# Block-diagonal keys built by DMA from the third group on, and a chunk's expert numbers loaded at once

## The diff under test

From group 2 on, SyncE issues 16 DMAs per group (4 in each of four steps `K`) that copy each head's 8 feature rows from the keys `kk` into `kbd`. The buffer's order of axes becomes head, sequence, column, so that a row of a copy is 4 x 64 floats, 1 KB. The zeros outside the blocks are those that the mask products of groups 0 and 1 leave; these two stay on GpSimd. The score matmul reads 8 pieces of 64 columns, 256 floats apart, and its first unit waits for all 16 copies. TensorE gets a register for each of the 53 tiles, and loads a chunk's numbers in one step, `E_reg`. All engines' order lists are new.

```diff
+KEARLY = 2
-        kbd = sb("kbd", [P, 2, BPG, HPR, SEQ])
+        kbd = sb("kbd", [P, 2, HPR, BPG, SEQ])
 ...
+                if name == "K":                                   # SyncE
+                    sp.wait_ge(kk_sb, at(i, 1, 1))
+                    wait(sp, s_ps, at(i - 1, UNITS, 0))
+                    for head in range(4 * n, 4 * n + 4):
+                        r, h = divmod(head, HPR)
+                        rows = slice(HALF * r + HD * h, HALF * r + HD * h + HD)
+                        sp.dma_start(kbd[rows, i % 2, h, :, :], kk[rows, i, 0, :].rearrange("p (n s) -> p n s", s=SEQ)
+                                     ).then_inc(kbd_in[i % 2], 16)
 ...
-                    pool.tensor_tensor(kbd[:, i % 2, n, :, :], spread(kk[:, i, 0, bass.ts(n, SEQ)].unsqueeze(1), 1, HPR),
-                                       headmask[:, :, :], ALU.mult).then_inc(kbd_last, 1)
+                    pool.tensor_tensor(kbd[:, i % 2, :, n, :], spread(kk[:, i, 0, bass.ts(n, SEQ)].unsqueeze(1), 1, HPR),
+                                       headmask[:, :, :], ALU.mult).then_inc(kbd_sb, 1)
 ...
                 if name == "S":                                   # TensorE
-                    wait(pe, kbd_last, at(i, BPG - KDVE, 2 * n + 2 - first) if first < 2 * n + 2 else 0)
+                    if i < KEARLY:
+                        pe.wait_ge(kbd_sb, at(i, BPG, 2 * n + 2))
+                    else:
+                        pe.wait_ge(kbd_in[i % 2], 16 * HEADS * ((i - KEARLY) // 2 + 1))
 ...
+                if name == "E_reg":
+                    pe.wait_ge(e_reg, i + 1)
+                    pe.load(which[i], zexp[0:1, i, 0:SLOTS[i]])
                 if name == "E":
-                    if n % 8 == 0:
-                        pe.wait_ge(e_reg, i + 1)
-                        some = min(8, SLOTS[i] - n)
-                        pe.load(which[0:some], zexp[0:1, i, n:n + some])
+                    if n == 0:
                         pe.wait_ge(w1_lo, EXPERTS)
-                    e = pe.snap(which[n % 8], min_val=0, max_val=EXPERTS - 1)
+                    e = pe.snap(which[i][n], min_val=0, max_val=EXPERTS - 1)
 ...
 SP_ORDER = """
+    ... W_w1.0 K0.2 W0.0 K1.2 F_ctx.6 K2.2 K3.2 F_x.6 F_x.7 K0.3 F_ctx.7 K1.3 K2.3 K3.3 K0.4 W1.0 K1.4 K2.4 K3.4
+    ... K0.6 K1.6 K2.6 K3.6 L0.0 L1.0 L2.0 K0.7 K1.7 K2.7 K3.7 L3.0 P0.0 ...
```

More of the change, by code:

```diff
@@ L61 @@
 X4B = 4
-KDVE = 0
 PE_FILL = 10
+KEARLY = 2
 TOP_STEPS = 2
@@ L71 @@
 PE_ORDER = """
[L72 to L86, removed]
@@ L87 @@
-    C_k.2 C_y.3 G0.6 C_r.2 H0.6 C_p.4 C_y.4 G1.6 C_v.2 C_x4.3 H1.6 C_k.3 G0.7 C_T.5 C_r.3 H0.7 C_s.5 G1.7 H1.7 C_T.6
-    C_x4.4 C_v.3 C_p.5 C_s.6 C_y.5 C_T.7 C_k.4 C_s.7 C_p.6 C_y.6 C_r.4 C_x4.5 C_p.7 C_y.7 C_k.5 C_v.4 C_x4.6 C_r.5
-    C_k.6 C_v.5 C_x4.7 C_r.6 C_k.7 C_v.6 C_r.7 C_v.7
+    F_ctx.0 F_ctx.1 W_qkv.0 F_k.0 F_v.0 F_T.0 W_sq.0 F_q.0 F_ctx.2 S0.0 F_k.1 F_k.2 T0.0 S1.0 W_small.0 F_T.1 T1.0
+    V0.0 F_q.1 V1.0 S0.1 O0.0 T2.0 Y0.0 T3.0 V2.0 F_T.2 V3.0 S1.1 O1.0 F_q.2 T0.1 F_v.1 Y1.0 T1.1 S0.2 V0.1 F_ctx.3
@@ new lines @@
+    V1.1 T2.1 W0.0 O0.1 F_k.3 Y0.1 T3.1 W1.0 B_T.0 S1.2 B_gate.0 T0.2 V2.1 V3.1 W2.0 T1.2 O1.1 F_v.2 W3.0 Y1.1 W4.0
+    T2.2 V0.2 F_ctx.4 V1.2 F_k.4 O0.2 T3.2 Y0.2 W5.0 V2.2 V3.2 F_T.3 W6.0 O1.2 F_q.3 W7.0 Y1.2 S0.3 F_v.3 B_T.1
+    F_ctx.5 S1.3 B_gate.1 T0.3 B_T.2 F_k.5 T1.3 B_gate.2 F_T.4 V0.3 F_q.4 V1.3 S0.4 T2.3 O0.3 F_T.5 Y0.3 F_q.5
+    B_pos.0 T3.3 S1.4 F_T.6 T0.4 V2.3 V3.3 F_q.6 T1.4 O1.3 F_v.4 Y1.3 S0.5 V0.4 F_ctx.6 V1.4 T2.4 F_k.6 O0.4 E_reg.0
+    T3.4 F_T.7 Y0.4 S1.5 V2.4 V3.4 T0.5 F_v.5 O1.4 Y1.4 T1.5 B_T.3 F_ctx.7 B_gate.3 S0.6 V0.5 V1.5 T2.5 F_k.7 T3.5
@@ new lines @@
+    O0.5 Y0.5 S1.6 B_T.4 F_q.7 N0.0 B_gate.4 T0.6 V2.5 V3.5 F_v.6 O1.5 T1.6 Y1.5 N1.0 E0.0 E1.0 S0.7 E2.0 B_T.5 E3.0
+    B_gate.5 N2.0 V0.6 V1.6 E4.0 O0.6 T2.6 Y0.6 E5.0 T3.6 B_pos.1 E6.0 N3.0 E7.0 T0.7 S1.7 E8.0 V2.6 V3.6 E9.0 E10.0
+    F_v.7 O1.6 E11.0 T1.7 E12.0 Y1.6 N4.0 E13.0 V0.7 V1.7 E_reg.1 E14.0 T2.7 O0.7 E15.0 E16.0 T3.7 Y0.7 E17.0 V2.7
+    V3.7 E18.0 O1.7 Y1.7 B_T.6 B_gate.6 B_T.7 B_gate.7 N0.1 B_pos.2 E0.1 G0.0 E1.1 N1.1 E2.1 E3.1 H0.0 N2.1 E4.1
+    E5.1 E_reg.2 E6.1 G1.0 E7.1 N3.1 E8.1 E9.1 H1.0 E10.1 E11.1 G0.1 N4.1 E12.1 E13.1 H0.1 E14.1 C_T.0 E15.1 E16.1
@@ new lines @@
+    C_s.0 N0.2 E17.1 E18.1 G1.1 N1.2 H1.1 E0.2 C_p.0 E1.2 C_y.0 G0.2 N2.2 H0.2 E2.2 C_T.1 E3.2 G1.2 C_s.1 E4.2 E5.2
+    H1.2 N3.2 C_x4.0 E6.2 C_k.0 E7.2 C_r.0 E8.2 G0.3 C_v.0 E9.2 C_p.1 E10.2 C_y.1 E11.2 H0.3 C_T.2 E12.2 G1.3 E13.2
+    C_s.2 H1.3 E14.2 G0.4 C_x4.1 H0.4 C_k.1 G1.4 H1.4 C_r.1 C_T.3 G0.5 C_v.1 C_s.3 C_p.2 H0.5 C_y.2 G1.5 C_p.3 H1.5
+    C_y.3 G0.6 C_T.4 H0.6 C_s.4 C_x4.2 G1.6 C_k.2 C_x4.3 H1.6 C_k.3 G0.7 C_p.4 C_r.2 C_T.5 H0.7 C_y.4 C_s.5 G1.7
+    C_r.3 C_v.2 H1.7 C_T.6 C_v.3 C_p.5 C_s.6 C_x4.4 C_y.5 C_k.4 C_T.7 C_p.6 C_s.7 C_y.6 C_x4.5 C_r.4 C_p.7 C_k.5
@@ L90 @@
+    C_y.7 C_r.5 C_v.4 C_x4.6 C_v.5 C_k.6 C_x4.7 C_k.7 C_r.6 C_r.7 C_v.6 C_v.7
 """.split()
 ACT_ORDER = """
[L92 to L109, removed]
+    F_ctx.0 F_ctx.1 W_qkv.0 F_k.0 F_n.0 F_v.0 F_T.0 F_q.0 F_ctx.2 F_n.1 F_k.1 S0.0 S1.0 F_k.2 T0.0 F_T.1 W_sq.0 T1.0
@@ new lines @@
+    F_q.1 S2.0 S3.0 W_small.0 O0.0 T2.0 F_n.2 T3.0 F_T.2 S0.1 S1.1 F_q.2 O1.0 T0.1 F_v.1 T1.1 S2.1 S3.1 F_ctx.3 T2.1
+    O0.1 W0.0 B_n.0 T3.1 B_T.0 S0.2 S1.2 W1.0 T0.2 F_k.3 W2.0 T1.2 O1.1 S2.2 F_v.2 W3.0 F_ctx.4 S3.2 T2.2 W4.0 O0.2
+    F_n.3 T3.2 F_k.4 W5.0 F_T.3 B_n.1 O1.2 F_q.3 W6.0 F_n.4 W7.0 F_v.3 S0.3 F_ctx.5 B_T.1 B_n.2 S1.3 T0.3 B_T.2
+    F_k.5 T1.3 F_T.4 F_n.5 F_q.4 B_gate.0 S2.3 S3.3 O0.3 F_T.5 T2.3 F_n.6 S0.4 F_q.5 T3.3 S1.4 F_T.6 T0.4 F_q.6 T1.4
+    O1.3 F_v.4 S2.4 F_ctx.6 F_k.6 S3.4 T2.4 F_n.7 O0.4 S0.5 T3.4 F_T.7 B_n.3 T0.5 S1.5 O1.4 F_v.5 B_T.3 T1.5 F_ctx.7
@@ new lines @@
+    S2.5 S3.5 T2.5 F_k.7 O0.5 B_n.4 S0.6 T3.5 B_T.4 F_q.7 S1.6 N0.0 T0.6 O1.5 F_v.6 N1.0 U0.0 S2.6 U1.0 B_n.5 T1.6
+    B_T.5 U2.0 U3.0 S3.6 O0.6 U4.0 T2.6 N2.0 S0.7 U5.0 B_gate.1 U6.0 T3.6 N3.0 U7.0 S1.7 U8.0 T0.7 U9.0 U10.0 U11.0
+    O1.6 F_v.7 T1.7 S2.7 S3.7 N4.0 U12.0 U13.0 U14.0 T2.7 O0.7 U15.0 T3.7 U16.0 U17.0 U18.0 O1.7 B_n.6 B_T.6 B_n.7
+    B_T.7 N0.1 J0.0 U0.1 U1.1 G0.0 N1.1 U2.1 B_gate.2 U3.1 J1.0 J0.1 N2.1 U4.1 U5.1 U6.1 G1.0 U7.1 N3.1 U8.1 U9.1
+    U10.1 U11.1 G0.1 U12.1 N4.1 U13.1 C_n.0 U14.1 C_T.0 U15.1 U16.1 J1.1 N0.2 U17.1 U18.1 G1.1 J0.2 C_p.0 N1.2
@@ new lines @@
+    C_pT.0 U0.2 U1.2 G0.2 C_n.1 J1.2 U2.2 C_T.1 U3.2 G1.2 N2.2 U4.2 D_n.0 U5.2 J0.3 C_x4.0 C_p.1 U6.2 C_k.0 J1.3
+    C_sq.0 U7.2 C_kr.0 U8.2 G0.3 N3.2 J0.4 U9.2 C_pT.1 C_n.2 U10.2 U11.2 J1.4 C_T.2 G1.3 U12.2 U13.2 D_n.1 U14.2
+    G0.4 C_x4.1 J0.5 C_p.2 G1.4 C_k.1 C_n.3 J1.5 C_sq.1 C_kr.1 C_T.3 C_out.0 G0.5 C_pT.2 J0.6 C_p.3 G1.5 C_pT.3
+    C_n.4 J1.6 G0.6 C_T.4 D_n.2 C_x4.2 G1.6 D_n.3 J0.7 C_x4.3 C_p.4 C_k.2 C_n.5 G0.7 C_k.3 C_pT.4 J1.7 C_T.5 C_kr.2
+    C_sq.2 C_out.1 C_n.6 G1.7 C_sq.3 C_kr.3 C_p.5 C_T.6 D_n.4 C_pT.5 C_x4.4 C_n.7 C_p.6 C_T.7 C_pT.6 C_out.2 C_k.4
@@ L110 @@
+    D_n.5 C_p.7 C_x4.5 C_sq.4 C_pT.7 C_out.3 C_kr.4 C_k.5 C_sq.5 D_n.6 C_kr.5 C_x4.6 D_n.7 C_out.4 C_x4.7 C_k.6
+    C_sq.6 C_k.7 C_sq.7 C_kr.6 C_out.5 C_kr.7 C_out.6 C_out.7
 """.split()
 DVE_ORDER = """
-    F_ln.0 F_ln.1 F_ag.0 F_m.0 F_ln.2 F_ln.3 F_ln.4 F_ag.1 F_m.1 M0.0 M1.0 S0.0 S1.0 F_ag.2 M2.0 M3.0 S2.0 S3.0
-    W_mix.0 R0.0 O0.0 M0.1 S0.1 Y0.0 M1.1 S1.1 W_gate.0 R1.0 O1.0 F_ln.5 M2.1 M3.1 Y1.0 S2.1 S3.1 B_ln.0 R0.1 O0.1
-    F_ln.6 F_ln.7 M0.2 S0.2 W_small.0 Y0.1 M1.2 S1.2 B_ag.0 R1.1 O1.1 W0.0 B_m.0 Y1.1 M2.2 W1.0 S2.2 Q0.0 B_ln.1
@@ L115 @@
[L115 to L134, removed]
+    F_ln.0 F_ag.0 F_ln.1 F_m.0 F_ln.2 F_ag.1 W_gate.0 F_ln.3 F_ln.4 F_ag.2 F_m.1 M0.0 S0.0 M1.0 S1.0 M2.0 M3.0 S2.0
@@ new lines @@
+    S3.0 R0.0 O0.0 M0.1 Y0.0 M1.1 S0.1 S1.1 R1.0 O1.0 F_ln.5 M2.1 M3.1 S2.1 S3.1 Y1.0 B_ln.0 B_ag.0 W_mix.0
+    W_small.0 R0.1 B_m.0 O0.1 M0.2 M1.2 S0.2 Y0.1 S1.2 W0.0 F_ln.6 F_ln.7 Q0.0 M2.2 S2.2 F_m.2 R1.1 O1.1 W1.0 Q1.0
+    W2.0 M3.2 Y1.1 S3.2 F_ag.3 W3.0 R0.2 O0.2 B_ln.1 B_ag.1 Y0.2 Q2.0 B_m.1 W4.0 R1.2 O1.2 W5.0 Y1.2 B_ln.2 F_m.3
+    B_ag.2 M0.3 M1.3 S0.3 S1.3 B_m.2 W6.0 W7.0 Q0.1 M2.3 S2.3 M3.3 Q0.2 Q1.1 S3.3 Q2.1 Q1.2 Q2.2 X0.0 X3.0 X1.0 X4.0
+    R0.3 X2.0 O0.3 M0.4 M1.4 Y0.3 S0.4 S1.4 Z0.0 Z1.0 Z2.0 Z3.0 Z4.0 X5.0 Z5.0 M2.4 Z6.0 Z7.0 X6.0 R1.3 O1.3 M3.4
@@ new lines @@
+    S2.4 S3.4 Z8.0 X7.0 Z9.0 Y1.3 B_ln.3 B_ag.3 M0.5 Z10.0 R0.4 Q3.0 O0.4 S0.5 M1.5 S1.5 Y0.4 Q3.1 B_m.3 M2.5 M3.5
+    R1.4 O1.4 S2.5 S3.5 Y1.4 Q3.2 B_ln.4 B_ag.4 Q0.3 Q1.3 Q2.3 M0.6 S0.6 R0.5 B_m.4 O0.5 M1.6 S1.6 Y0.5 M2.6 Q0.4
+    M3.6 Q1.4 Q2.4 R1.5 O1.5 N0.0 S2.6 S3.6 Y1.5 B_ln.5 B_ag.5 E0.0 B_m.5 N1.0 E1.0 M0.7 M1.7 Q0.5 Q1.5 S0.7 E2.0
+    R0.6 O0.6 Q2.5 X0.1 E3.0 X1.1 X2.1 Y0.6 E4.0 N2.0 X3.1 E5.0 Z0.1 X4.1 S1.7 Z1.1 Z2.1 Z3.1 E6.0 Z4.1 Z5.1 Z6.1
+    Z7.1 E7.0 M2.7 M3.7 Z8.1 E8.0 R1.6 O1.6 E9.0 Z9.1 E10.0 X5.1 N3.0 E11.0 X6.1 X7.1 S2.7 Y1.6 S3.7 Z10.1 Q3.3 R0.7
@@ new lines @@
+    Q3.4 E12.0 B_ln.6 E13.0 O0.7 N4.0 B_ag.6 E14.0 E15.0 Y0.7 Q3.5 E16.0 R1.7 O1.7 B_m.6 E17.0 E18.0 Y1.7 B_ln.7
```

(14 more changed lines are left out.)

55 lines of the change are left out of this document (25 added, 30 removed).

## The program it belongs to

```python
def xattn0(x, context, Wq, Wk, Wv, Wo, bo):          # 16 heads of 8 features
    q, k_, v = heads(x @ Wq.T), heads(context @ Wk.T), heads(context @ Wv.T)
    attn = softmax(einsum('bthd,bchd->bhtc', q * inv4, k_ * inv4))
    return einsum('bhtc,bchd->bthd', attn, v).reshape(b, t, e) @ Wo.T + bo

def ffn0(x, Wg, W1, b1, Wo, bo):                     # 8 experts, the best 2 of each token
    topk_val, topk_idx = top_k(softmax(x @ Wg.T), 2)
    ...
    for e in range(E):
        a, b = split(x @ W1[e].T + b1[e], 2)
        out = out + ((a * sigmoid(b)) @ Wo.T + bo) * comb[..., e:e + 1]

x = x + xattn0(layernorm(x), ctx, ...)
x = x + ffn0(layernorm(x), ...)
x = x + xattn1(ctx, layernorm(x), Wq)                # one head, causal, keys are the values
x = x + ffn1(layernorm(x), ...)                      # token-shift mixing, relu squared, sigmoid gate
```

## Baseline

| what | before |
|---|---|
| median time of 3 runs | 240.86 us |
| the profiled execution's own time | 242.06 us |
| its span | 240.0 us |
| TensorE busy (PE) | 205.5 us, 86% |
| VectorE busy (DVE) | 170.8 us, 71% |
| ScalarE busy (ACT) | 157.9 us, 66% |
| GpSimd busy (POOL) | 141.8 us, 59% |
| mean granted TensorE clock | 0.941 of full speed |

### Its profile

The page is one execution under the profiler, slowest core; times in us unless marked ns, Lnnn a source line. Parts: engine busy times, 40 slices in busy tenths (PEclk is TensorE's granted clock), DMA queues, the critical chain, the costliest instruction groups (busy, mean ns, idle before and its releaser), DMA issues.

```text
span 240.0 us, 5975 instructions
## 1 busy us (share of the span) xinstructions
PE 205.5 (86%) x1754; PEld 144.1 (60%) x1754; DVE 170.8 (71%) x616; ACT 157.9 (66%) x421; POOL 141.8 (59%) x165
## 2 busy tenths in 40 slices
...
GB/s 144 226 281 264 295 43 4 1 3 3 1 0 36 47 33 140 18 97 113 113 132 146 191 79 113 180 194 146 135 174 203 168 133 103 113 66 22 16 54 44
DMA packets 31630, 25.63 MB, mean 107 GB/s; under 512 B 3016, under 2 KB 29040, under 8 KB 31600
## 3 DMA queue, kind: packets, MB, share of 16 engines
...
## 4 chain that ended last, share of the span: by engine, by line
PE 53%; DVE 16%; issue 13%; DMA 7%; ACT 6%; POOL 3%; SPq 0%; DVEq 0%; ACTq 0%; POOLq 0%
PE ps L1179 7%; PE ps L1159 6%; PE ps L1168 5%; DMA gg<-gs_slots,dest 4%; PE ps L1238 3%; PE ps L1240 3%; PE ps L1239 3%; PE ps L1221 2%; PE ps L1305 2%; DVE w_nat L979 2%; PE ps L1076 2%; PE ps L1068 2%; DVE ssub L810 2%; PE ps L1189 2%; PE ps L1121 2%
## 5 line engine op out<-in xcount | busy, mean ns | idle before, releaser
L537 POOL TENSOR_TENSOR kbd<-kk,headmask 128x512 f32<-128x512 f32 x32 | 40.1, 1274 | 8.2 <-ACT kk L612 7.0
L559 POOL DMA_INDIRECT gg<-gs_slots,dest x32 | 31.2, 975 | 21.6 <-DMA gs_slots<-w_nat 9.3
L548 POOL DMA_INDIRECT xs_slots<-xnB,dest x32 | 31.3, 979 | 20.8 <-DVE dest L955 11.9
L668 ACT ACTIVATE th<-ps 128x256 f32<-128x256 f32 x53 | 20.1, 382 | 16.7 <-PE ps L1240 15.0
L1238 PE MATMUL ps<-w,xsT 128*128 x53 | 21.1, 399 | 11.2 <-DVE w_nat L979 5.4
L979 DVE SCALAR_TENSOR_TENSOR w_nat<-th,ps 128x256 f32<-128x256 f32 x53 | 21.6, 412 | 8.4 <-ACT th L668 8.0
L804 DVE TENSOR_REDUCE mx<-ps 128x8 f32<-128x512 f32 x32 | 21.5, 681 | 7.9 <-PE ps L1159 7.8
L639 ACT ACTIVATE pT<-ps 128x512 f32<-128x512 f32 x32 | 19.0, 595 | 7.2 <-PE ps L1168 6.0
L1179 PEld LDWEIGHTS ps<-vx,pT 128*64 128x64 f32 x512 | 16.9, 137 | 8.9 <-issue 4.3
L810 DVE TENSOR_TENSOR ssub<-ps,mx 128x512 f32<-128x512 f32 x32 | 21.3, 679 | 0.3 <-issue 0.2
L1168 PE MATMUL ps<-ident,prob 128*128 128x128 f32 x128 | 20.6, 285 | 0.8 <-ACT pT L639 0.7
...
## 6 DMA issues: line engine op xcount, KB each, us to landing
...
xs_slots<-xnB,dest POOLq DMA_INDIRECT x32, 2.3
```

The source lines that it names most:

```text
L537: pool.tensor_tensor(kbd[:, i % 2, n, :, :], spread(kk[:, i, 0, bass.ts(n, SEQ)].unsqueeze(1), 1, HPR), headmask[:, :, :], ALU.mult).then_ ...
L548: pool.indirect_dma_start(xs_dram[c % XREG][:, :], bass.IndirectOffsetOnAxis(ap=dest[:, c, k, u:u + 1], axis=0), xn["B"][:, i % XSBUF, t, ...
L559: pool.indirect_dma_start(gg[:, t % 2, k, :], None, gs_dram[c][:, :], bass.IndirectOffsetOnAxis(ap=dest[:, c, k, u:u + 1], axis=0)).then_i ...
```

## On the chip

Run time went up by 11.4%.

The changed kernel takes 269.54 us (median of 4 runs, 267.23 to 273.28) against 241.06 us (by now the median of 4 runs): 1.1138 times the time before, 95% interval 1.104 to 1.1236, about 27 us slower. The forecast was 236.0 us. All ratios compare runs in the chip's faster state alone, which leaves out the run of 273.28 us here, so they differ a little from the quotients of the medians.

A forecast was written before the change was run, and what follows sets the result against it. The prediction took TensorE and VectorE together to bound the attention of the first 135 us. It summed 240.9 - 2 (GpSimd) - 3 (expert-number loads) = 235.9 us and forecast 236.0 us, range 231.0 to 241.5 us.

The forecast's parts named there:

- should land well ahead of the scores that read them: Attention, groups 2 to 7: the 96 added DMAs of 8 KB arrive early, as keys are projected ahead; no time charged.
- way to a slower kernel: Score matmuls 0.5 us late in six groups, loads of 19 costing twice those of 8: about 244 us; slower by over 1%: 0.11.
- The second term: Expert-number loads on TensorE's queue: three loads instead of eight, partly hidden behind other waits, gain 3 us.
- a fixed price per load: Expert-number loads: each costs the same whatever it brings, so 5 x 1.5 = 7.5 us go; no separate chance given.
- a price by the number: Expert-number loads: cost goes by how many numbers are loaded, so nearly nothing is gained; no separate chance given.
- The first term: GpSimd, freed of 24 mask multiplications: norms and expert-slot scatters no longer queue, expert matmuls get input sooner, gaining 2 us.

## Looking back

### Why the prediction was wrong

The prediction was 236.0 us: 2 us from a relieved GpSimd, 3 us from fewer loads of expert numbers, and nothing for the added DMAs. Measured were 269.54 us, 1.1138 times the time before (1.104 to 1.1236).

**The main cause: handing out the 96 key copies on SyncE's queue.** Each takes about 0.67 us there, 0.625 us of it the instruction; 16 per group are 10.8 us in a row, and where a group's first score matmul had to wait, it started 1.4 to 2.0 us after the last one was handed out. With the number of copies halved, and the bytes, lists and loads kept, the kernel took 244.1 us; with a quarter of them 245.0 us (both compute other scores, in the same steps and shapes). So some 24 of the 27 us hang on the number of DMAs. With 16 copies, SyncE's queue is 21% of the chain that ended last; it was 0%. In the kernel before with the copies in the mask products' place as the only change, the time was 257.33 us, 16 us more, and TensorE stood 7.23 and 6.13 us before the first scores of groups 6 and 7.

**The step that failed: "should land well ahead of the scores that read them".** The prediction counted bytes (96 x 8 KB) and looked at when keys are projected; in its sum it set the time to issue at zero. The trace of before had the price: SyncE's queue shows loads of 128 KB at half a microsecond each, here four in a row (start, us):

```profile
4.02 2.00 SPq L427 DMA_DIRECT2D xall<-in_x  x4
```

16 x 0.5 us = 8 us per group is the estimate from that. And the kernel before has 4.9 us from the end of writing group 6's keys on ScalarE to its first scores:

```profile
84.94 0.60 ACT L612 ACTIVATE kk<-ps 128x512 f32<-128x512 f32 x1 [0.27 <-PE ps L1122]
90.47 1.09 PE L1159 MATMUL ps<-kbd,w_nat 64*64 64x512 f32 x8
```

That comparison alone forecasts a wait. The prediction's way to a slower kernel named the in-order queue, but put 0.5 us on a group: its 244 us are 240.9 + 6 x 0.5, with no gain from the loads, though its own condition on them (three loads of about 3 us, 9 us together, in place of 12 us) leaves some. With 16 copies the last group's first scores came 21.8 us later than with 4, six groups together.

**Why it adds up.** SyncE stood from 37.99 to 51.41 us, because TensorE, in order, projects group 3's keys only behind the late scores of group 2, and ScalarE writes them out at 50.79 us; then SyncE handed out the 48 copies of groups 3, 4 and 5 one behind the other until 87.7 us, with one load and one fill between them, those of groups 4 and 5 from 3.7 and 3.0 us after their keys were there. The copies of groups 6 and 7 began as soon as their keys came, and group 7's took 12.4 us from the first issue to the first scores (110.83 to 123.25). This is read from the traces. With four copies the new lists have 9.1 to 13.0 us from keys to first scores, and in groups 3, 6 and 7 clearly less than those 12.4 us; the old lists have 12.8 to 15.4 us in groups 2 to 5, and 4.9 and 7.1 us in groups 6 and 7. Copies cost 16 us in the old lists and about 24 us in the new ones; what makes the difference was not tried apart. Of the 24 us, 13.0 are more idle time of TensorE, and 11.2 are more busy time for the same 1754 matmuls, at a mean granted clock of 0.908 against 0.941. Not settled is how the mask product would do in well-fitted new lists: with it entered there by hand the kernel took 261.95 us. Its products began up to 7.4 us after their keys, behind norms and scatters in GpSimd's in-order list, but how much of the loss that makes is not shown.

**The second term, 3 us from fewer loads, had the wrong sign.** Of the two cases that the prediction set side by side, a fixed price per load and a price by the number, it gave weight to the first, and the second is nearer: eight loads took 12.4 us together, three took 11.7 us, and 10.2 us where nothing else was changed. It isn't clean, for loads of 8 took 0.80 to 2.86 us and loads of 19 took 2.15 and 5.16 us; what sets that spread is open. The Trainium skill, "Runtime: NRT & Kernel Launch", section "Instruction fetch mechanics", puts such a load at about 200 ns per register even in bulk; 2.15/19 to 4.39/15 us are 113 to 293 ns here, so the trace agrees in kind, though not in one number.

What the prediction also lacked is that several short loads can hide more than a few long ones. With four copies per group, three loads made TensorE stand 11.7 us before the matmuls behind them, eight loads 7.7 us, and the kernel took 1.0149 and 0.9996 times the time before. In the old lists this does not show: with the loads alone changed the kernel took 245.65 us, a ratio of 1.0173 (1.0095 to 1.0252), but TensorE stood 8.8 us behind the three loads and 8.7 us behind the eight. Its busy time was the same too (205.6 and 205.5 us), so that a lower clock behind the one stand of 4.26 us is not the cause; where that loss comes from is open.

**The first term, 2 us from GpSimd, was not seen.** GpSimd's busy time did fall, from 141.8 to 112.9 us. With four copies per group, the new lists and the old loads the kernel took 242.22 us, a ratio of 0.9996 (0.9945 to 1.0047): the relief, the new lists and 24 copies gave nothing together. That fits an engine with 3% of the chain; the relief by itself was not run.

**The sum that holds:** about 24 us for the number of copies (the spans of 265.2 and 241.0 us with 16 and 4) and 3 to 4 us for the long loads in the new lists (241.0 and 237.4 us with three and eight loads).
